# Feed-forward weights made inside the attention stage, tiles without a barrier, adapter product as two packed matmuls

## What was changed

The stages `attend`, `ffn_weights` and `feed_forward` become one block. The buffers of the weights and of the tiles are views of attention buffers that are no longer used at that point, PSUM banks too. The small loads are issued in chunk 0, and the 4-bit weights are unpacked in the last chunk: the products that spread scales and zeros over the rows (`spread_groups`) stand between its output products, `dequantise` on VectorE, the widening to fp32r on GpSimd. The adapters are turned between the last output products, C and the row are made behind them, the first tiles are turned between. The rows of B' are kept as a high and a low part (gathers of 64 KB). The adapter product becomes two fp32r matmuls, high h and low h stacked against the doubled high rows, and h with the rows of ones against the low rows and the bias: VectorE makes four 64x128 pieces of h a tile instead of one, and ScalarE copies the high rows of B' to partitions 64 to 127 (`double`).

TensorE at the end of attention:

```diff
-            output(NC - 1, 0, 1, early, False)
+            chunk(NC - 1, False, True)
+            output(NC - 1, 0, 1, every, False)
             weigh(NC - 1, 1, True)
-            output(NC - 1, 0, 1, late, False)
+            turn_adapter(0)
+            turn_adapter(1)
             output(NC - 1, 1, 0, every, False)
+            turn_adapter(2)
+            turn_adapter(3)
             output(NC - 1, 1, 1, every, False)
+            for m in range(4):
+                adapter_rows(m)
+            bias_row()
+            feed_pe(pe, layer_rows)
```

New in the last chunk, and behind attention:

```diff
+            def spread_groups(j):
+                pe.wait_ge(picked, 1)
+                pe.wait_ge(scores_turned, 2 * NC - 2 + j // 2)
+                if j > 0:
+                    pe.wait_ge(half_done, j)
+                pe.matmul(z_ps, pick[:, j, :], zeros[:, :], start=True, stop=True)
+                pe.matmul(sc_ps, pick[:, j, :], scales, start=True, stop=True).then_inc(spread, 1)
...
+            def adapter_rows(m):
...
+                for j in range(4):
+                    pe.matmul(q_banks[m], bt_hi[:, m, j, :], wf[:, j, :], start=(j == 0), stop=False)
+                    mm = pe.matmul(q_banks[m], bt_lo[:, m, j, :], wf[:, j, :], start=False, stop=(j == 3))
...
+            def layer_rows(k):
...
+                for j in range(4):
+                    pe.matmul(dst, w_hi[:, j, k::4], wf[:, j, :], start=(j == 0), stop=False)
+                    mm = pe.matmul(dst, w_lo[:, j, k::4], wf[:, j, :], start=False, stop=(j == 3))
...
+            def dequantise(j):
+                dve.wait_ge(spread, j + 1)
+                dve.wait_ge(w_unpacked, j + 1)
+                nc.vector.tensor_tensor(wf[:, j, :], w_int[j % 2][:, :], z_ps, ALU.subtract).then_inc(centred, 1)
+                dve.wait_ge(centred, j + 1)
+                if j > 0:
+                    dve.wait_ge(wf_done, j)
+                nc.vector.tensor_tensor(w_half[:, :], wf[:, j, :].bitcast(F32), sc_ps, ALU.mult).then_inc(half_done, 1)
```

TensorE ahead of the first tile, and the end of a tile:

```diff
+        pe.wait_ge(b_lo_done, 2)
+        turn(0, 0, True)
+        layer_rows(0)
+        layer_rows(1)
+        pe.wait_ge(row_done, 1)
+        turn(0, 1, True)
+        layer_rows(2)
+        layer_rows(3)
+        pe.wait_ge(b_lo_done, 4)
+        pe.wait_ge(ones_set, 4)
+        pe.wait_ge(bias_done, 2)
+        pe.wait_ge(fc_lo_done, 4)
...
-                pe.wait_ge(h_masked, n + 1)
+            pe.wait_ge(h_split_done, n + 1)
+            pe.wait_ge(h_ones_done, n + 1)
             pe.wait_ge(b_rows_in[q], 64 * (i + 1))
-                pe.matmul(f_ps[p][:, :], f["h_t"][p][:, :], f["b_rows"][q][:, :], start=False, stop=True).then_inc(f_done, 1)
+            pe.wait_ge(b_doubled, n + 1)
+            pe.matmul(f_ps[p], f["h_split"][p], f["b_rows"][q][:, 0, :], start=False, stop=False)
+            pe.matmul(f_ps[p], f["h_ones"][p], f["b_rows"][q][:, 1, :], start=False, stop=True)\
+                .then_inc(f_done, 1)
```

ScalarE and VectorE in the loop:

```diff
+        def double(i, q):
+            act.wait_ge(b_rows_in[q], 64 * (i + 1))
+            nc.scalar.activation(f["b_rows"][q][64:128, 0, :], f["b_rows"][q][0:64, 0, :], ACT.Copy).then_inc(b_doubled, 1)
...
             for m in range(2):
-                    step(i, 2 * m, first)
-                    step(i, 2 * m + 1, first)
+                if not (first and m == 0):
+                    step(i, 2 * m, first)
+                    step(i, 2 * m + 1, first)
+                double(i, 2 * m)
+                double(i, 2 * m + 1)
                 if m == 0 and not first:
                     for q in (2, 3):
                         exchange(RING * (i - 1) + q, q)
...
+                nc.vector.tensor_tensor(f["h_own"][p], h_ps[m][rows, :], mask[rows, :], ALU.mult)\
+                    .then_inc(h_masked, 1)
+                nc.vector.tensor_tensor(split[0:64, :], h_ps[m][rows, :], mask[rows, :], ALU.mult).then_inc(h_hi_done, 1)
+                nc.vector.tensor_tensor(ones[0:64, :], h_ps[m][rows, :], mask[rows, :], ALU.mult).then_inc(h_ones_done, 1)
...
+                nc.vector.tensor_tensor(split[64:128, :], f["h_own"][p], split[0:64, :].bitcast(F32), ALU.subtract)\
+                    .then_inc(h_split_done, 1)
```

More of the change, by code:

```diff
@@ L580, in _, with feed_forward, feed_sync, gather @@
             fold_lo(NH // 4 - 1)
-def attend(nc, t, w, scratch, f):
+def feed_forward(nc, f, scratch, out):
+    TURN_AT = 2
+    out_rows = out.rearrange("b s n -> (b s) n")
+    xt, xt_hi, xt_lo, x1, y = f["xt"], f["xt_hi"], f["xt_lo"], f["x1"], f["y"]
+    xt_ps, h_ps, f_ps = f["xt_ps"], f["h_ps"], f["f_ps"]
+    slots, mask, adapters, lora_a = f["slots"], f["mask"], f["adapters"], f["lora_a"]
+    x1_in, b_rows_in, y_out = f["x1_in"], f["b_rows_in"], f["y_out"]
+    x1_turned, xt_copied, xt_hi_done, xt_lo_done = f["x1_turned"], f["xt_copied"], f["xt_hi_done"], f["xt_lo_done"]
+    a_ordered, h_done, h_masked, h_hi_done = f["a_ordered"], f["h_done"], f["h_masked"], f["h_hi_done"]
+    h_ones_done, b_doubled, h_split_done = f["h_ones_done"], f["b_doubled"], f["h_split_done"]
+    f_done, y_done = f["f_done"], f["y_done"]
+    const_in, b_stored, ones_set, bias_done, adapters_in, b_ordered, fc_lo_done, b_lo_done, row_done, x_stored = (
+        f["consts"][name] for name in ("const_in", "b_stored", "ones_set", "bias_done", "adapters_in", "b_ordered",
+                                       "fc_lo_done", "b_lo_done", "row_done", "x_stored"))
+    def feed_sync(sp):
+        sp.wait_ge(const_in, 48)
+        def gather(n, q, batches):
+            for b in range(batches):
+                s = sp.value_load(slots[0:1, bass.ds(n * BT + b, 1)], min_val=0, max_val=NSLOT - 1)
+                rows = scratch["lora_bf"][bass.ds(s * R, R), :, :]
+                sp.dma_start(f["b_rows"][q][b * R:(b + 1) * R, :, :].bitcast(F32), rows).then_inc(b_rows_in[q], 16)
+        sp.wait_ge(b_stored, 64)
+        for q in range(RING):
+            gather(q, q, BT)
+        with sp.Fori(1, NT // RING) as i:
+            for q in range(RING):
+                sp.wait_ge(f_done, RING * i + q - RING + 1)
+                gather(RING * i + q, q, BT - 1)
+    def feed_pool(pool, out_done, last_output):
+        def select(i, q, first):
+            n = RING * i + q
+            if not first:
+                pool.wait_ge(h_done, 2 * i + q // 2 - 1)
+            for b in range(BT):
+                s = pool.value_load(slots[0:1, bass.ds(n * BT + b, 1)], min_val=0, max_val=NSLOT - 1)
+                ins = nc.gpsimd.tensor_copy(lora_a[q][:, :, b, :].unsqueeze(1),
+                                            adapters[:, bass.ds(s, 1), :].rearrange("p s (k r) -> p s k r", k=KB))
+            ins.then_inc(a_ordered, 1)
+        pool.wait_ge(const_in, 48)
+        pool.wait_ge(b_ordered, 4)
+        pool.wait_ge(adapters_in, 16)
+        for q in range(RING):
+            select(0, q, True)
+        pool.wait_ge(a_ordered, RING)
+        pool.wait_ge(out_done, last_output)
+        for q in range(RING):
+            nc.gpsimd.memset(f["b_rows"][q][64:128, 1, :].bitcast(F32), 0.0).then_inc(f["rows_zero"], 1)
+        for p in range(2):
+            nc.gpsimd.memset(f["h_ones"][p][64:128, :].bitcast(F32), 0.0).then_inc(f["ones_zero"], 1)
+        pool.wait_ge(f["rows_zero"], RING)
+        pool.wait_ge(f["ones_zero"], 2)
+        for p in range(2):
+            for one in (64, 96):
+                nc.gpsimd.memset(f["h_ones"][p][one:one + 1, :].bitcast(F32), 1.0).then_inc(ones_set, 1)
+        pool.wait_ge(ones_set, 4)
+        with pool.Fori(1, NT // RING) as i:
+            for q in range(RING):
+                select(i, q, False)
+    def feed_pe(pe, layer_rows):
+        def turn(i, q, first):
+            n = RING * i + q
+            pe.wait_ge(x1_in[q], 16 * (i + 1))
+            if not (first and q < 2):
+                pe.wait_ge(xt_copied, n - 1)
+            xv = x1[q].rearrange("p (m k) -> p k m", k=KB)
+            for k in range(KB):
+                mm = pe.transpose(xt_ps[q % 2][:, k, :], xv[:, k, :], f["ident"][:, :])
+            mm.then_inc(x1_turned, 1)
+        def adapt(i, m, first):
+            pair = 2 * i + m
+            pe.wait_ge(xt_copied, 2 * pair + 2)
+            pe.wait_ge(a_ordered, 2 * pair + 2)
+            if not first:
+                pe.wait_ge(h_masked, 2 * pair - 2)
+            for k in range(KB):
+                for p in range(2):
+                    mm = pe.matmul(h_ps[m][64 * p:64 * p + 64, :], lora_a[2 * m + p][:, k, :, :],
+                                   xt[2 * m + p][:, k, :], start=(k == 0), stop=(k == KB - 1))
+            mm.then_inc(h_done, 1)
+        def layer(i, q, first, turn_next):
+            n, p = RING * i + q, q % 2
+            pe.wait_ge(xt_lo_done, n + 1)
+            pe.wait_ge(xt_hi_done, n + 1)
+            if not (first and q < 2):
+                pe.wait_ge(y_done, n - 1)
+            for k in range(KB):
+                if k == TURN_AT and turn_next:
+                    turn(*turn_next)
```

(263 more changed lines are left out.)

586 lines of the change are left out of this document (166 added, 420 removed).

## What the kernel has to compute

```python
x = x + attn(cond(x, tok15, cond_weights), w_qa, g_qa, w_qb, w_kva, g_kva, w_kvb, w_o)  # x: 128 x 32 x 512, 32 heads
# then the feed-forward on a per-row adapter layer:
w = ((w_int - z_int[g_idx]).astype(float16) * scales[g_idx])       # 4 bits, 512 x 512, groups of 128
A, Bm = lora_As[tok23], lora_Bs[tok23]                             # slots of 32, R = 16
h = einsum('bti,oi->bto', x, W) + b + einsum('btr,bro->bto', einsum('bti,bir->btr', x, A), Bm) * 2.0
x = x + einsum('bsi,io->bso', h, w) + bias
```

## Where the time went without the edit

| what | before |
|---|---|
| time, median of 3 (range) | 1173.31 us (1170.93 to 1174.09) |
| profiled execution, its span | 1171.91 us, 1169.7 us |
| busy: PE, DVE, ACT, POOL | 1103.9, 676.0, 435.4, 263.1 us |
| granted clock, mean | 0.977 |
| x load of a tile, ACT queue, issue to landing | 3.2 us, 256 KB, x28 |
| gather of adapter rows, SP queue | 2.2 us, 32 KB, x100 |
| bias row (L1227), 8 matmuls | 3.6 us |
| ACT copy of 64x512 (L869) | 593 ns |

### Profiler output for the unedited kernel

The page is one execution under the profiler, slowest core; times in us unless marked ns, Lnnn a source line. Parts: engine busy times, 40 slices in busy tenths (PEclk is TensorE's granted clock), DMA queues, the critical chain, the costliest instruction groups (busy, mean ns, idle before and its releaser), DMA issues. The chain is left out here.

```text
span 1169.7 us, 24668 instructions
## 1 busy us (share of the span) xinstructions
PE 1103.9 (94%) x8096; PEld 904.3 (77%) x8096; DVE 676.0 (58%) x1029; ACT 435.4 (37%) x866; POOL 263.1 (22%) x400
## 2 busy tenths in 40 slices
PE   5999986999999999999999999999999975799998
PEld 5888865778888788888888788887888854577776
DVE  2555545576766667557676576666766647333332
ACT  4878863223333233333333233332333313122221
POOL 2122112222222223222232223222222202121220
PEclk9999997999999999999999999999999995899999
DMA  7777622312223233232232322323223225144453
GB/s 209 227 212 231 211 63 57 84 50 82 81 65 99 54 85 85 66 100 65 68 92 65 99 75 53 96 65 94 81 51 99 56 66 142 50 142 136 136 150 107
DMA packets 91288, 118.40 MB, mean 101 GB/s; under 512 B 26859, under 2 KB 44914, under 8 KB 91126
## 3 DMA queue, kind: packets, MB, share of 16 engines
q1 hardware_dynamic: 81718, 101.33, 31.1%
q10 hardware_dynamic: 9536, 16.65, 5.0%
HBM read 60.25 MB, written 24.12 MB: 72 GB/s over the span
## 5 line engine op out<-in xcount | busy, mean ns | idle before, releaser
L919 POOL TENSOR_TENSOR rot<-rot_a,rot_b 128x512 f32<-128x512 f32 x128 | 193.1, 1518 | 600.1 <-DVE rot_b L949 600.1
L812 PE MATMUL o_ps<-n_hi,c_hi 128*128 128x512 f32 x512 | 209.5, 409 | 2.5 <-DVE c_lo L989 2.5
L814 PE MATMUL o_ps<-n_hi,c_lo 128*128 128x512 f32 x512 | 203.1, 397 | 0.0
L813 PE MATMUL o_ps<-n_lo,c_hi 128*128 128x512 f32 x512 | 202.9, 396 | 0.0
L989 DVE TENSOR_TENSOR c_lo<-bank,c_hi 128x1024 fp32r<-128x1024 f32 x64 | 78.4, 1225 | 155.3 <-ACT c_hi L884 155.3
L760 PE MATMUL bank<-q_split,w_hi 128*128 128x256 f32 x512 | 145.7, 285 | 2.9 <-PEq L70 2.9
L763 PE MATMUL bank<-q_split,w 128*128 128x256 f32 x512 | 145.4, 284 | 0.0
L762 PE MATMUL bank<-q_split,w_hi 128*128 128x256 f32 x512 | 145.4, 284 | 0.0
L764 PE MATMUL bank<-q_split,w 128*128 128x256 f32 x512 | 145.4, 284 | 0.0
L761 PE MATMUL bank<-q_split,w_lo 128*128 128x256 f32 x512 | 145.3, 284 | 0.0
L812 PEld LDWEIGHTS o_ps<-n_hi,c_hi 128*128 128x128 f32 x512 | 96.8, 189 | 46.4 <-issue 27.6
(11 more groups left out here) (154 smaller groups left out, 1864.2 us busy)
## 6 DMA issues: line engine op xcount, KB each, us to landing
heads<-rot SPq DMA_DIRECT2D x512, 64.0 KB, 2.0
x_in<-in_x SPq DMA_DIRECT2D x16, 512.0 KB, 5.9
wo<-in_L_attn_w_o SPq DMA_DIRECT2D x8, 1024.0 KB, 5.7
x_res<-in_x SPq DMA_DIRECT2D x16, 512.0 KB, 4.3
s_x<-x_out SPq DMA_DIRECT2D x16, 512.0 KB, 3.1
out<-y ACTq DMA_DIRECT2D x32, 256.0 KB, 3.3
x<-s_x ACTq DMA_DIRECT2D x28, 256.0 KB, 3.2
b_rows<-s_lora_bf SPq DMA_DIRECT2D x100, 32.0 KB, 2.2
```

What stands on the lines that cost most here:

```text
L812: pe.matmul(o_ps[:, tl, :], c_hi[:, j, toks], w["n_hi"][:, n, :], start=(n == 0), stop=False)
L813: pe.matmul(o_ps[:, tl, :], c_hi[:, j, toks], w["n_lo"][:, n, :], start=False, stop=False)
L814: mm = pe.matmul(o_ps[:, tl, :], c_lo[:, j, toks], w["n_hi"][:, n, :], start=False, stop=(n == 15))
L919: nc.gpsimd.tensor_tensor(rot[:, :, g, :], rot_a[g % 2][:, :, :], rot_b[g % 2][:, :, :], ALU.add).then_inc(rope_added, 1)
```

## A guess before measuring

TensorE was taken to bound attention and the feed-forward loop, but not the stretch between. Terms 26 + 2 + 4 - 5 gave 27 to 29 us less: 1144 us, range 1132 to 1155.

## On the chip

New time over old: 0.9684, so faster.

| | before | after |
|---|---|---|
| time, median (range) | 1172.45 us (1170.93 to 1174.09) | 1134.22 us (1132.30 to 1135.30) |
| span of the profiled execution | 1169.7 us | 1133.2 us |
| busy PE, DVE, ACT | 1103.9, 676.0, 435.4 us | 1085.6, 689.6, 456.1 us |
| granted clock, mean | 0.977 | 0.988 |

The ratio is 0.9684, 95% interval 0.9666 to 0.9701: the kernel is 38 us faster. The page's slices of 28 us show where: the dip in slices 32 to 34 has gone, in TensorE's work and in its clock.

What follows compares the result with a forecast made beforehand.

Steps and rivals of the forecast that it cites:

- The main cause, the handover: Between attention and feed-forward: unpacking and loads hidden, first tile starts near 989 us instead of 1015, 26 us in the sum.
- The last chunk, 6 us: Attention's last chunk: group products, turns and small stalls add 6 us.
- A warm first tile, 2 us: First tile: clock high from the start instead of half clock before it, 2 us more gained.
- The packed adapter product, 13 us on TensorE: Feed-forward loop: two packed products take 0.46 us instead of 0.87, 13 us over 32 tiles if nothing else binds.
- The step that failed: Feed-forward pairs: ScalarE's two copies delay the next x1 load, losing up to 0.8 us a pair; 4 of 13 us kept.
- a wait in front of a copy, in the first round: First round of tiles: copies wait for all sixteen gathers, holding back the first next load, 5 us lost once.
- The moment at which TensorE wants the load: Feed-forward pairs: TensorE wants the next load at about 4.93 us, while it lands at 5.75.
- The rival: Copies, exchanges and loads lengthen every pair by 3 us, beside a stalled last chunk: 1180 us; chance of slower 0.03.

## Looking back

### Why the prediction was right in its range and wrong in one term

The forecast was 1144 us with a range of 1132 to 1155; measured were 1134.22 us, 2 us inside its lower edge. The gain was forecast as 27 to 29 us and is 38. The prediction was right on the handover between attention and the first tile (26 us forecast, 24 measured) and wrong on the tiles: it gave them 1 us net, and they gained 13. The range held both.

**The main cause, the handover: held.** Between attention's last residual and the adapter product h of the first pair of tiles, 51.9 us passed before the change, of which TensorE was busy 29.5; after it 21.6 us pass, of which TensorE idles 1.72. Against the 30.2 us gained stand 6.2 us by which attention's last chunk and its tail grew: 24 net. Undoing single parts shows what makes up some of it. With the unpacking of the 4-bit weights put behind attention again the kernel took 1146.40 us, 12.9 more than with the change, and its handover was 12.1 us longer. With the first tiles held back behind all weights it took 1145.74 us, 11.4 more; 4.9 of them lie in the handover and 5.1 in the first two pairs. The other 13 of the 30.2 us, what the loads in attention's first chunk, the adapters turned inside attention and the missing barriers bring, were not undone by themselves.

**The last chunk, 6 us: held.** I counted group products, turns and small stalls. The last chunk and its tail grew from 75.08 to 81.32 us; TensorE was busy 4.9 us more in it and idle 1.3 us more. Two groups of turned adapters of 1.1 us each are in the first, and a wait of 1.73 us for the unpacking ahead of the last scores is in the second. The unpacking's own price there stays open: without it the chunk shrank by 1.3 us only, but ScalarE's reordering of the adapters, 4.5 us ahead of the last exponential, then held that exponential for 2.2 us instead of 0.8, and the clock fell to 0.50 over 952 to 956 us.

**A warm first tile, 2 us: held, and a little more.** Before, the stretch from 1006 to 1021 us ran at a granted clock of 0.66, and the first pair took 12.31 us instead of 9.45; after, the clock is 1.00 from the first tile on and the first pair took 8.61 us. That is 2.9 us from the clock and 0.8 from the packed product.

**The packed adapter product, 13 us on TensorE: the size held.** The plain float32 product held TensorE for 0.87 us, the two packed ones for 0.46. The Trainium skill, page "FP8 and Floating Point Precision", section "TensorE Precision Notes", counts four passes for a true float32 product; the trace agrees nearly, with 0.87 us against 0.23 for one fp32r product of the same shape. The pairs fell from 9.45 us to 8.61 where nothing waits, 13.4 us over 16 pairs. With the plain product put back alone the kernel took 1143.62 us, 9.0 more, and its tiles 10.2 us more in the trace.

**The step that failed: that ScalarE's two new copies would hold the next x load back in every pair.** I let the load leave 2.55 us after the pair's second turn and lost up to 0.8 us a pair, so that only 4 of the 13 us stayed. It leaves after 1.46 us, where it left after 1.45 before the change, and in every second pair after 1.76 instead of 1.62. I had added the copies' run time to the load's issue, but ScalarE's sequencer handed the copies over and issued the transfer at once: the load left at 1052.16 us, the first copy began at 1052.66. The Trainium skill, page "Advanced Engine Details and Errata", section "Engine Queue Depths", gives ScalarE a queue of 8 instructions; the trace agrees as far as it goes, with two copies queued when the load leaves. What did delay a load was a wait in front of a copy, in the first round, where a copy waited 0.87 us for its gather and the turn behind it 1.54 us for the load. I had put 5 us on that. With ScalarE's stores, next loads and gathers moved ahead of the copies, the second pair was 1.8 us shorter and all tiles together 1.6 us; the times of the two kernels, 1131.95 and 1134.22 us, cannot be told apart by their intervals.

So I let this chain take 14 us from the tiles, 9 in all pairs and 5 in the first round, and it takes 3.4: 1.8 in the second pair, 0.9 in the fourth, whose load left on time and landed late, and 0.7 in all the others. The moment at which TensorE wants the load, 4.93 us after the turn, was right: it is 4.92 in a pair without waits. A load that leaves after 1.76 us and lands 3.2 later comes at 4.96, so some of the next turns have to wait for it a little: the one at 1046.89 us by 0.33 us in its weight load.

With the measured terms in place of the forecast ones, 24.0 us for the handover, 2.9 for the clock and 10.1 for the packed product net of the chain (13.4 less 3.4), less the 0.45 us by which the last chunk began late, the sum is 36.5 us, the difference of the spans.

The rival, a kernel slowed by 3 us in every pair by the chain of copies, exchanges and loads beside a stalled last chunk, did not come about: the 3.4 us are for all pairs together.

### What to carry to other kernels

Between two stages look for the stretch in which the bounding engine is idle or at half clock, and ask which of its inputs could have been made earlier on engines with slack: here two separate delays, the unpacking and the start of the first tiles, were each worth 11 to 13 us. When judging whether new work on an engine delays a transfer in the same program, look first for the waits ahead of it and not for run time: here a load left 0.50 us ahead of two copies that stood before it in the program, and was late only where a copy had to wait for a gather. Putting one part of a change back shows its price only if nothing else takes its place: with the unpacking gone from the last chunk, another engine's reordering held the same exponential. A small product in plain float32 among packed ones was worth splitting here, where TensorE bounds the loop, although two other engines take on more work for it (9.0 us).

### What the runs showed of the hardware that was not expected

A DMA issued by ScalarE's program behind two copies of 0.6 us left 0.50 us before the first of them began. In the kernel with the first tiles held back behind all weights, TensorE waited 1.72 us, turned two tiles in 1.21 and waited 4.73 us; the granted clock was 0.94 over 988 to 990 us, 0.50 from 990 to 1000, six microseconds of it with TensorE at work again, and 1.00 from 1000 on. The first pair took 2.7 us more than with the change, without a wait in it.
